# A macaron block on one core: the first FFN transposes and routes all tokens before its shared groups, and its last shared group moves behind the expert blocks

**Trace summary.** The page is one execution under the profiler, slowest core; times in us unless marked ns, Lnnn a source line. Parts: engine busy times, 40 slices in busy tenths (PEclk is TensorE's granted clock), DMA queues, the critical chain, the costliest instruction groups (busy, mean ns, idle before and its releaser), DMA issues.

```text
span 672.6 us, 11100 instructions
## 1 busy us (share of the span) xinstructions
PE 552.5 (82%) x3678; PEld 368.9 (55%) x3716; DVE 487.7 (73%) x1009; ACT 230.5 (34%) x457; POOL 329.7 (49%) x296
## 2 busy tenths in 40 slices
PE   1485877849999999809879999989959999999970
PEld 1243333428777777504648566544347777777520
DVE  3888799976777777659887663749847777777588
ACT  1335765243333333103515343453323333333130
POOL 0363354765777776403140303054667677775360
PEclk9988998969999999957999999999979999999985
DMA  8875700044444521083200100110026454520099
GB/s 324 314 290 186 296 1 1 0 156 132 163 157 147 188 95 33 2 308 98 95 32 32 50 14 17 63 48 1 0 68 199 139 165 158 168 96 17 10 382 357
DMA packets 35554, 84.15 MB, mean 125 GB/s; under 512 B 8618, under 2 KB 8746, under 8 KB 34352
## 3 DMA queue, kind: packets, MB, share of 16 engines
q0 software_dynamic: 15040, 33.60, 15.3%
q1 hardware_dynamic: 13408, 37.13, 15.0%
q10 hardware_dynamic: 7056, 12.74, 5.0%
HBM read 61.92 MB, written 37.22 MB: 147 GB/s over the span
## 4 chain that ended last, share of the span: by engine, by line
PE 56%; DVE 27%; issue 6%; ACT 4%; DMA 3%; POOL 3%; ACTq 0%; another core or an unknown queue 0%; DVEq 0%; SPq 0%; POOLq 0%
PE bank L641 13%; PE bank L871 6%; PE bank L872 6%; PE bank L875 6%; PE bank L852 6%; DVE x L963 4%; DVE x L961 4%; DVE w L980 3%; DVE st L989 3%; PE bank L771 2%; PE bank L813 2%; PE bank L890 2%; PE bank L805 2%; PE bank L650 2%; PE bank L868 2%
## 5 line engine op out<-in xcount | busy, mean ns | idle before, releaser
L382 POOL DMA_INDIRECT y_d<-xT,sidx x94 | 95.3, 1014 | 58.5 <-DVE xT L1232 52.9
L376 POOL DMA_INDIRECT work<-xn_d,gidx x94 | 99.4, 1058 | 39.0 <-issue 25.7
L871 PE MATMUL bank<-w,xT 128*128 x376 | 89.1, 277 | 0.0
L872 PE MATMUL bank<-w,xT 128*128 x376 | 89.0, 276 | 0.0
L351 POOL TENSOR_TENSOR rstd<-veps,mhalf 128x4 f32<-128x4 f32 x12 | 13.5, 1121 | 144.8 <-DVE veps L998 144.8
L569 ACT ACTIVATE xT<-bank 128x128 f32<-128x128 f32 x94 | 26.1, 278 | 169.9 <-PE bank L875 169.9
L1211 DVE TENSOR_TENSOR xT<-xT,bank 128x128 f32<-128x128 f32 x94 | 27.0, 287 | 76.5 <-ACT xT L569 76.5
L641 PE MATMUL bank<-xT,sw 128*128 128x512 f16 x336 | 78.7, 393 | 4.4 <-ACT shared L494 2.2
L641 PE MATMUL bank<-w,work 128*128 x282 | 76.2, 379 | 1.6
L1223 DVE TENSOR_TENSOR xT<-bank,xT 128x512 f16<-128x512 f32 x94 | 63.8, 679 | 5.5 <-ACT xT L575 5.5
L852 PE MATMUL bank<-keep,work 128*128 128x128 f32 x376 | 58.5, 279 | 10.7 <-DMA work<-xn_d,gidx 10.7
(11 more groups left out here) (181 smaller groups left out, 1102.8 us busy)
## 6 DMA issues: line engine op xcount, KB each, us to landing
xT<-y_d SPq DMA_DIRECT2D x16, 512.0 KB, 7.4
w<-w_in SPq DMA_DIRECT2D x7, 1024.0 KB, 6.4
xn_d<-xn ACTq DMA_DIRECT2D x20, 256.0 KB, 2.0
work<-y_d SPq DMA_DIRECT2D x10, 512.0 KB, 7.5
x<-x_in SPq DMA_DIRECT2D x4, 1024.0 KB, 12.9
out<-x ACTq DMA_DIRECT2D x16, 256.0 KB, 5.6
w<-w_in SPq DMA_DIRECT2D x1, 3584.0 KB, 11.6
xn_d<-work ACTq DMA_DIRECT2D x12, 256.0 KB, 2.2
```

The source lines that it names most:

```text
L376: pool.indirect_dma_start(xg[:, s, :], None, xn_d[l][:, :], bass.IndirectOffsetOnAxis(ap=gidx[:, b:b + 1], axis=0), bounds_check=last_toke ...
L382: pool.indirect_dma_start(y_d[l][:, :], bass.IndirectOffsetOnAxis(ap=sidx[:, b:b + 1], axis=0), yo[:, s, :], None, bounds_check=last_resul ...
L871: pe.matmul(o, xgT[:, r, c, 0, :], weights(c, 0), start=False, stop=False)
L872: pe.matmul(o, xgT[:, r, c, 0, :], weights(c, 1), start=False, stop=False)
```

**Old kernel.**

| what | value |
|---|---|
| median of 3 runs | 675.32 us (674.13 to 675.4) |
| the profiled execution's own time | 674.91 us |
| its span | 672.6 us |
| mean granted TensorE clock | 0.939 of full speed |
| TensorE matmuls busy | 552.5 us, 82% of the span |
| VectorE busy | 487.7 us, 73% |
| ScalarE busy | 230.5 us, 34% |
| GpSimd busy | 329.7 us, 49% |

**Task.**

```python
x = x + 0.5 * ffn(layernorm(x))
x = x + attn(layernorm(x))             # one head of 128, per sequence
x = x + 0.5 * ffn(layernorm(x))        # the same weights

def ffn(xt):
    scores = softmax(xt @ router_w + router_b) + router_bias
    # the best 2 of 4 groups of experts by their largest score, then the best 2 experts in them
    y = sum of gate[e] * (silu(xt @ w1[e] + b1[e]) * (xt @ w2[e] + b2[e]) @ w3[e] + b3[e])
    z = silu(xt @ sw1 + sb1) * (xt @ sw2 + sb2) @ sw3 + sb3
    return y + z
```

**Patch.**

- `x` is loaded whole before the shared expert's weights.
- In the first FFN ScalarE normalises (scale and bias per row, with the bias computed by VectorE in `shifts`), and all 16 tiles are transposed and multiplied with the router's weights before the first shared group.
- The first FFN's shared group 3 moves behind the expert blocks on TensorE, ScalarE and GpSimd, and group 0's transposed halves move to a buffer in `w3`.
- The one-hots read their constant operand from PSUM, in both FFNs.
- The 48 weight pieces are spread anew.

```diff
-        PIECES = [[0, 0, 4, 0, 2, 2, 2, 2], [2, 2, 2, 2, 2, 2, 2, 2], [2, 2, 2, 2, 1, 1, 0, 0], [0, 0, 0, 0, 3, 3, 2, 2]]
-        CUTS = [0, 12, 28, 36, NP]
+        PIECES = [[2, 1, 1, 1, 1, 1, 2, 1], [2, 1, 1, 1, 1, 1, 2, 1], [2, 2, 2, 1, 1, 1, 1, 1], [0, 0, 0, 0, 5, 4, 4, 4]]
+        CUTS = [0, 0, 18, 29, NP]
...
-        BEFORE = [G, G - 1]
+        BEFORE = [G - 1, G - 1]
...
-        YIN_AT = [0, 1, 2, 3, 6, 7, 4, 5] + [0, 1, 6, 7] * 2 + [2, 6, 7, 8, 9, 10, 11, 12] * 2
+        YIN_AT = [2, 12, 6, 7, 6, 7, 0, 1] + [0, 1, 6, 7] * 2 + [2, 6, 7, 8, 9, 10, 11, 12] * 2
...
+                if n == 6:
+                    sp.wait_ge(zadd_s, NT)
...
             sp.wait_ge(wlo_s, SMALL)
+            sp.wait_ge(gu_s, 2 * SF)
             sp.dma_start(w3[:, 0:2 * PIECE], w12_in[:, n12 - 2 * PIECE:]).then_inc(w3_s, 16)
...
# GpSimd
-            for g in range(G):
+            for g in TURN[0][:BEFORE[0]]:
                 shared_part(0, g)
             experts(0)
+            for g in TURN[0][BEFORE[0]:]:
+                shared_part(0, g)
             pool.wait_ge(bo_in_s, 16)
             rsqrt(STAT_ORDER.index(("a", 0)))
...
# ScalarE
+            def normalize(g, i):
...
+                nc.scalar.activation(xn_slots[XN_AT[j]], x[:, g * GT + i, :], ACT.Identity, bias=shift[:, g, i:i + 1],
+                                     scale=rstd[:, g, i:i + 1]).then_inc(xn_s, 1)
...
+            for g in range(G):
+                for i in range(GT):
+                    copy_T("f0", g, i)
+                    if g < G - 1:
+                        normalize(g + 1, i)
...
-            shared_part(0, 0, [("f0", g, i) for g in (1, 2) for i in range(GT)], [("f0", 3, i) for i in range(GT)])
-            router_exp(0)
-            for g in range(1, G):
+            shared_part(0, 0)
+            for g in range(1, G - 1):
                 shared_part(0, g)
+            high_parts(SMALL + sum(map(sum, PIECES[:G - 1])), sum(PIECES[G - 1]))
             experts(0)
+            shared_part(0, G - 1)
...
# TensorE
-            for i in range(GT):
-                fill("f0", 0, i)
+            for g in range(G):
+                for i in range(GT):
+                    fill("f0", g, i)
             flush()
-            shared_part(0, 0, [("f0", g, i) for g in (1, 2) for i in range(GT)], [("f0", 3, i) for i in range(GT)])
+            shared_part(0, 0)
             shared_part(0, 1)
-            shared_part(0, 2, between=prefix)
-            shared_part(0, 3, between=table)
+            prefix(0)
+            shared_part(0, 2)
+            table(0)
             experts(0)
+            shared_part(0, 3)
...
# VectorE
+                count, entry = bank[1][:, 256:256 + P], bank[1][:, 384:384 + NK]
+                ve.tensor_copy(count, cnt16[:, :])
+                settle(ve.tensor_copy(entry, kc(C_TK, NK)))
...
-                    ve.tensor_tensor(ohr[:, half, :], cnt16[:, :].unsqueeze(1).to_broadcast([P, NT, P]),
+                    ve.tensor_tensor(ohr[:, half, :], count.unsqueeze(1).to_broadcast([P, NT, P]),
...
+            def shifts(g):
+
+                ve.wait_ge(rstd_s, g + 1)
+                ve.scalar_tensor_tensor(out=shift[:, g, :], in0=mv[:, g, :, 0], scalar=-1.0, in1=rstd[:, g, :], op0=ALU.mult,
+                                        op1=ALU.mult).then_inc(shift_s, 1)
```

More of the change, by code:

```diff
@@ L93, in macaron_kernel @@
         rstd = sb("rstd", [P, 3 * G, GT])
+        shift = veps[:, 0:G, :]
         mhalf = sb("mhalf", [P, GT])
@@ L172, in macaron_kernel @@
         var_s = sem("variance_ready")
-        rstd_s = sem("rstd_ready")
+        rstd_s, shift_s = sem("rstd_ready"), sem("shift_ready")
         xn_s = sem("xn_ready")
@@ L244, in stores_from @@
             return sum(XN_AT[n] == slot and LN_TILE[n][0] != "a" for n in tiles)
+        first_xT = w3[:, 0:2048].bitcast(F16).rearrange("p (c v n) -> p c v n", c=KC, v=2)
         last_xT = work[:, 2048:4096].bitcast(F16).rearrange("p (c v n) -> p c v n", c=KC, v=2)
         def halves_of(kind, g):
+            if (kind, g) == ("f0", 0):
+                return first_xT
             return last_xT if (kind, g) == ("f1", G - 1) else xTp[:, XT_SLOT[kind, g], :, :, :]
-        XT_SLOT = {("f0", g): g % 3 for g in range(G)} | {("a", g): 2 for g in range(G)} | {("f1", g): g for g in range(G - 1)}
+        XT_SLOT = {("f0", g): g % 3 for g in range(1, G)} | {("a", g): 2 for g in range(G)} | {("f1", g): g for g in range(G - 1)}
         SPLITS = [(raw_rw, rw[:, :, 0, :], rw[:, :, 1, :])]
@@ L275, in weights_ready @@
                 eng.wait_ge(w3_s, 48)
-        share = lambda tiles, m: list(tiles)[m * len(tiles) // (2 * SF):(m + 1) * len(tiles) // (2 * SF)]
         TURN = [[0, 1, 2, 3], [1, 3, 2, 0]]
         SH = lambda l, g: l * G + TURN[l].index(g)
-        BEFORE = [G, G - 1]
+        BEFORE = [G - 1, G - 1]
         TILES = [[GT * g + i for g in sorted(TURN[l][:BEFORE[l]]) + TURN[l][BEFORE[l]:] for i in range(GT)] for l in range(2)]
@@ L317, in _ @@
             sp.dma_start(raw_rw, rw_in).then_inc(rw_s, 16)
+            for g in range(1, G):
+                sp.dma_start(x[:, g * GT:(g + 1) * GT, :], xv[:, g * GT:(g + 1) * GT, :]).then_inc(x_s[g], 16)
+            sp.dma_start(work[:, 0:NONCE], once_in).then_inc(once_s, 16)
             sp.dma_start(raw_sw12, sw12_in).then_inc(sw12_s, 16)
-            sp.dma_start(work[:, 0:NONCE], once_in).then_inc(once_s, 16)
-            sp.dma_start(x[:, GT:2 * GT, :], xv[:, GT:2 * GT, :]).then_inc(x_s[1], 16)
             sp.dma_start(raw_sw3, sw3_in).then_inc(sw3_s, 16)
             sp.dma_start(bo[:, :], bo_in).then_inc(bo_in_s, 16)
-            for g in range(2, G):
-                sp.dma_start(x[:, g * GT:(g + 1) * GT, :], xv[:, g * GT:(g + 1) * GT, :]).then_inc(x_s[g], 16)
             n12 = KC * E * 2 * FI
@@ L415, in _ @@
             pool.wait_ge(mhalf_s, 1)
-            rsqrt(0)
-            rsqrt(1)
+            for g in range(G):
+                rsqrt(g)
             pool.wait_ge(once_s, 16)
@@ L427, in _ @@
             settle(pool.tensor_tensor(raw, raw, mid, ALU.subtract))
-            rsqrt(2)
             mask = lambda k: keep[:, C_MASK3 + k:C_MASK3 + k + 1].to_broadcast([P, D])
@@ L435, in _ @@
             pool.tensor_copy(b3[:, :], acc).then_inc(consts_s, 1)
-            rsqrt(3)
-            for g in range(G):
+            for g in TURN[0][:BEFORE[0]]:
                 shared_part(0, g)
             experts(0)
+            for g in TURN[0][BEFORE[0]:]:
+                shared_part(0, g)
             pool.wait_ge(bo_in_s, 16)
@@ L473, in _, with shared_part @@
             last_rows = [[("f1", 3, 0)], [("f1", 3, 1), ("f1", 3, 2)], [("f1", 3, 3)], []]
-            def shared_part(l, g, beside_gate_up=(), beside_down=(), beside=None, between=None):
+            def normalize(g, i):
+                j = LN_AT["f0", g, i]
+                if i == 0:
+                    act.wait_ge(shift_s, g + 1)
+                if slot_before(j):
+                    act.wait_ge(tr_s, TR_AT[LN_TILE[slot_before(j)[-1]]] + 1)
+                    act.wait_ge(xn_out[XN_AT[j]], 16 * stores_from(XN_AT[j], range(j)))
+                nc.scalar.activation(xn_slots[XN_AT[j]], x[:, g * GT + i, :], ACT.Identity, bias=shift[:, g, i:i + 1],
+                                     scale=rstd[:, g, i:i + 1]).then_inc(xn_s, 1)
+            def shared_part(l, g, beside=None, between=None):
                 u = SH(l, g)
                 def spread(q):
-                    if l == 0:
+                    if l == 0 and g < G - 1:
                         high_parts(SMALL + sum(map(sum, PIECES[:g])) + sum(PIECES[g][:q]), PIECES[g][q])
-                beside_down = list(beside_down)
                 def high_part(f):
@@ L500, in shared_part @@
                         nc.scalar.activation(sh_u, bank[4][:, :], ACT.Identity, bias=keep[:, C_SB2 + f:C_SB2 + f + 1]).then_inc(shact_s, 1)
-                    for tile in beside[m] if beside else share(beside_gate_up, m):
+                    for tile in beside[m] if beside else ():
                         copy_T(*tile)
+                    if u == m == 0:
+                        router_exp(l)
                     if m == 2:
@@ L518, in shared_part @@
                     nc.scalar.activation(sh_z[:, i % 2, :], bank[5 + n % 3][:, :], ACT.Copy, scale=0.5 / (WS * WS)).then_inc(zc_s, 1)
-                    if beside_down:
-                        copy_T(*beside_down.pop(0))
                     spread(2 * SF + i)
@@ L599, in _ @@
             act.wait_ge(keep_in_s, 16)
[L600 to L605, removed]
+            for i in range(GT):
+                normalize(0, i)
+            for g in range(G):
[3 more added lines that the diff above has]
+                        normalize(g + 1, i)
+                    if (g, i) == (0, 1):
+                        high_parts(0, 1)
+                    if g == 2:
+                        high_parts(1 + i, 1)
+                    if g == 3 and i % 2:
```

(67 more changed lines are left out.)

**Forecast.** Up to the first expert block one serial stretch was taken to bound the kernel: logits, choice on VectorE, slots, table, indices, last expert-weight pieces. Experts 12 us earlier, 4 charged for the moved group: -8, so 667 us, range 658 to 675.

**After the run.** New time over old: 1.0161, so slower.

The kernel became slower: 686.31 us (median of 4 runs, 684.28 to 686.65) against 675.31 us, a ratio of 1.0161 with a 95% interval of 1.0136 to 1.0185: 11.0 us or 1.6%, clear of the spread of the runs. The span of the profiled execution is 682.5 us (672.6 before).

A forecast was written before the change was run, and what follows sets the result against it.

The forecast's parts named there:

- the experts start about 12 us earlier: First expert block: its first matmul, at 148.76 us before, was to start about 12 us earlier.
- sum of four terms: Ahead of the experts: logits at 46 us, choice ending near 90, indices at 117, last weight pieces about 19 us.
- All logits at 46 us: Routing in the first FFN: all sixteen tiles' logits estimated at 46 us instead of 71.7.
- The choice ends near 90: Choice on VectorE: with shared groups 0 and 1 beside it until near 88 us, ends near 90, against 103.8.
- The indices at 117: Row indices after the choice: at 117 us, 15 earlier; PSUM operands may save 4, three more woven pieces cost 2.
- The saving that was forecast for the one-hots: Slots and one-hots between choice and indices, 28 us before: operands in PSUM may save 4 us.
- The last pieces take 19 us: Behind the indices: 19 weight pieces left instead of 12, most also on ScalarE, so 15.5 us becomes about 19.
- The moved group fills a gap and costs 4 us: Behind the experts: fills a TensorE gap of about 19 us; attention's rstd waits behind four GpSimd adds, charged 4 us.
- The stated way to the other side: Slower case, chance 0.14: ScalarE delivers pieces late, experts start only 3 us earlier, rstd 6 us late, ending near 678.

**Why the prediction was wrong.**

The forecast was 667 us, faster, and the kernel took 686.3, slower by 11.0. It was wrong in direction, and the step that failed is its sentence that the experts start about 12 us earlier: they started 3.5 us later. That sentence was a sum of four terms, which put the first expert matmul at 136; it came at 152.28. By terms the 16.3 us between are: the logits 6.5 late, the choice 0.4 longer than forecast, the stretch from the choice to the indices 4.3 longer, the last pieces 5.0 longer. The other step, 4 us for the moved group behind the experts, was 2.4 too small.

**The main cause.** Against the kernel before, two parts of the change made it slower, by about as much each. Ahead of the experts: the first expert matmul waits for all 48 splits of the expert weights, and the change starts them later and leaves more of them at the end. With the splits left out of both kernels the changed one started its experts at 125.05 us and the kernel before at 131.85, a gain of 6.8; with the splits they started at 152.28 and 148.76, a loss of 3.5. Behind the experts: the moved shared group. With that group alone put back in front the kernel took 679.91 us (ratio 1.0086, against 1.0161 for the change), though its experts started no earlier, at 153.13: 5.5 of the 11.0 us are left without it. The normalisation on ScalarE and the new order of the loads were not taken back alone.

The 6.8 us also show that the forecast's 12 were out of reach for this order even without a single split: VectorE then had its choice done early and stood 15.4 us for a count that TensorE makes only behind groups 0 and 1, and 6.4 us for the table behind group 2.

**All logits at 46 us.** They came at 52.5, a gain of 19.2 instead of 25.7. This is not the expert splits' doing: without them the choice started at 53.5. A normalised tile takes the place of an earlier one, and its write waits until that one's store to memory has landed. The first FFN's sixteen stores took 6.5 us from issue to landing (median; 2.5 in the kernel before). They now run in a stretch where the transfers move 361 GB/s, against 267 up to the same point before; that the loads hold them up was not tried. The chain of waits of the changed kernel shows one of these stores, in start, duration and what was waited for:

```profile
30.45 8.68 DMA xn_d<-xn
39.94 0.61 ACT sw L604
41.07 0.70 DVE xT L996
```

Another 3 us of the same chain are the constants that VectorE builds from 47.0 to 50.0, between the low parts of two tiles; TensorE stands 2.6 us there.

**The choice ends near 90.** It ended at 96.9, late by the 6.5 us of the logits and 0.4 more. The idea was right: the woven pieces come from ScalarE only as the shared groups proceed on TensorE, and the choice grew from 32.1 us to 44.4, where the forecast had 44 (46 to 90). That the size fits is partly luck: groups 0 and 1 took 38 us (52.2 to 90.3) instead of the 42 that were forecast, and the choice ended 6.6 us behind them instead of 2. The exponentials of the choice also wait, 4.4 us, because ScalarE's program has them behind the first gate-up of group 0 (the matmuls of its first layer). VectorE's timeline of the changed kernel shows the waits, in brackets:

```profile
58.73 0.42 DVE L1135 TENSOR_REDUCE s<-bank 128x16 f32<-128x256 f32 x1 [4.43 <-ACT bank L579]
...
85.71 1.23 DVE L1005 SCALAR_TENSOR_TENSOR w<-w 128x512 f16<-128x512 f32 x1 [2.50 <-ACT w L604]
...
105.00 0.69 DVE L1005 SCALAR_TENSOR_TENSOR w<-w 128x512 f16<-128x512 f32 x1 [5.42 <-ACT w L604]
```

**The indices at 117.** They came at 128.3, only 3.8 us earlier than before. From the choice's end they took 31.3 us, where the forecast had 27 and the kernel before took 28.2. The saving that was forecast for the one-hots came: the large operation went from 3.24 us to 2.28, and the whole group from 13.2 to 8.7. How much of it is the operand in PSUM isn't shown here, because GpSimd, which was adding beside these operations before, stood idle beside them in the changed kernel. (With group 3 put back in front GpSimd was adding again, from 117.2 to 122.6, and the large operation took 2.28 us beside it.) The last row above ate the saving: TensorE had waited 6.7 us for the choice before it could begin group 2, ScalarE makes the next piece behind group 2's first gate-up, and VectorE stood 5.4 us for it. After those 6.7 idle us TensorE's granted clock was 0.50 from 97.0 to 101.0, and the first 48 matmuls of group 2 took 12.18 us, against 10.52 in group 1.

**The last pieces take 19 us.** It was 24.0, against 16.7 before, which the prediction put at 15.5. It charged 3.5 us for the seven pieces more. VectorE's timeline of the kernel before gives the price of one (first and last row of the twelve):

```profile
135.94 3.45 DVE L980 SCALAR_TENSOR_TENSOR w<-w 128x512 f16<-128x512 f32 x5
...
144.82 2.66 DVE L980 SCALAR_TENSOR_TENSOR w<-xn,w 128x512 f16<-128x512 f32 x2
```

Before, 12 pieces took 11.5 us (135.94 to 147.48), 0.96 each, so by these rows seven more were worth 6.7 us and not 3.5; in the changed kernel 19 pieces took 17.7 us (133.34 to 150.99), 0.93 each. ScalarE stood idle for 14 us in front of them, held in its order by a copy whose buffer GpSimd frees only after the indices, but its program lets it run only two pieces ahead of VectorE, which waited 0.82 and 0.75 us for the first of them, so an earlier start would probably have saved little. With four of the pieces split before the first shared group the stretch took 21.2 us and the experts started 2.0 us earlier: fewer pieces behind the indices do bring the start forward.

**The moved group fills a gap and costs 4 us.** The gap was there: TensorE ended the group at 306.4. The rstd behind the residual adds came 4.8 us later than before, measured from the first expert matmul: 3.4 of them are the longer wait for the adds, 1.0 the operations of VectorE that add the experts' results, three of which are longer beside the moved group's work on GpSimd, and 0.4 the later arrival of these results. The cost was 5.8 us by the first row maximum of the attention's softmax (319.61 - 148.76 before, 328.90 - 152.28 after), and 6.4 by the end. The order on GpSimd is a part: with the rstd ahead of three adds it came 3.6 us earlier, but 1.7 were kept. The loads into the group's own buffers wait for its last add too: they were issued at 308.86, and at 303.11 with the group in front. What that costs was not measured alone; how the cost grows from 4.8 us at the rstd to 6.4 at the end stays open.

The stated way to the other side was the right mechanism (ScalarE delivers the pieces late, the rstd comes late), with 678 us for it. It supposed experts 3 us earlier; they were 3.5 later. It was given a chance of 0.14, too little for a change that took 12 pieces out of free gaps and left VectorE as many pieces to make.

**What to carry to other kernels.**

Before a stage is pulled forward, list every wait that joins at its far end. Here the experts wait for the indices and for the last weight split, both on VectorE, and the splits that had filled idle gaps were pushed behind the gain. Price such a remainder by the rows at hand: 12 pieces in 11.5 us before would have given 18.3 for 19, where 17.7 were measured. Work moved into an idle gap of one engine takes its place in the order of every engine it uses: look for the short operation behind it (here an rstd of 1.05 us) that the next stage waits for.

**What the runs showed of the hardware.**

A GpSimd operation holds up a VectorE operation with both inputs in SBUF. In the kernel with the rstd moved ahead of three adds, timelines of GpSimd and of VectorE:

```profile
296.44 1.16 POOL L365 TENSOR_TENSOR shared<-shared 128x512 f16<-128x512 f32 x1 [1.84 <-ACT shared L502]
296.69 1.45 DVE L987 SCALAR_TENSOR_TENSOR x<-work,gates,x 128x512 f32<-128x512 f32 x1
```

The same operation where GpSimd is idle, in the kernel with the group put back in front:

```profile
296.82 0.73 DVE L983 SCALAR_TENSOR_TENSOR x<-work,gates,x 128x512 f32<-128x512 f32 x1
```

It takes 0.73 us there. Beside GpSimd it ends at 298.14, which is 0.54 us behind the end of GpSimd's operation at 297.60, as if it could hardly begin before. The changed kernel has three more that begin during a GpSimd operation: they take 1.22, 1.03 and 0.92 us and end 0.55, 0.54 and 0.55 us behind it. By the Trainium skill, page "SBUF — State Buffer", section "Who interferes with whom", the two engines share a pair of SBUF ports under an exclusive lock, and a VectorE operation with both inputs in SBUF contends with GpSimd's reads for it; these rows agree with that. The woven pieces have two inputs in SBUF as well, and averaged 1.17 us in the choice (21.02 us for 18), where GpSimd was busy with tensor operations for 22.5 us of 44.4, and 0.85 behind the indices (16.18 for 19), where its tensor operations, the four adds between the gathers, took 5.1 us of 23.9.

The sixteen stores of the first FFN's normalised tiles took 2.5 us from issue to landing before (median, 6.5 at most) and 6.5 after (12.2 at most), where they run beside the loads; a store that was on the chain of waits took 8.68 us. That the loads are the cause was not tried.
